# A decoder layer with 64 experts: the slot buffer zeroed in long rows, and unused slots told by a count per expert

## The edit

The zero source is no longer a buffer of 80 x 2 x 193 values with token numbers in it but 4256 columns of the expert weights' buffer on 128 partitions, cleared by GpSimd. The slot buffer is filled in one transfer of rows of 3860 values (15,440 bytes) where it was two of rows of 193 values (772 bytes); `acc1` in rows of 4256 values where it was rows of 128. The bytes stay the same. The expert weights' first loads wait for the fill. The last column of an unused slot is now zero. One matmul of the running choices against ones gives the count of each expert, and four VectorE instructions form from it, for each slot, `filled` (1 or 0) and `sink` (0 or the spare row). In each expert one copy of the token numbers becomes two instructions, number x filled + sink.

```diff
-ZROWS = 76
+ZSLOTS = SLOTS * (DIM + EXPERTS + 1) // P // 4
+ZACC = (TOKENS + CAP) * DIM // P
+    c[0:HALF, C_SLOT:C_SLOT + 2] = np.arange(HALF)[:, None] + np.arange(2)[None] * HALF
+    c[0:HALF, C_SINK:C_SINK + 2] = c[0:HALF, C_SLOT:C_SLOT + 2] + TOKENS
-        blank = sb("blank", [HALF, 2, ROW])
+        filled = sb("filled", [HALF, 2, EXPERTS])
+        sink = sb("sink", [HALF, 2, EXPERTS])
+        zeros = EWT[:, :, :].rearrange("p a b -> p (a b)")
# sync
             sp.wait_ge(s_blank, 1)
-            for h in range(2):
-                sp.dma_start(slots.rearrange("(n h p) c -> h p n c", h=2, p=HALF)[h],
-                             blank[:, h, :].unsqueeze(1).to_broadcast([HALF, EXPERTS, ROW])).then_inc(s_fill, 16)
-            rest = (TOKENS + SPARE) // ZROWS
-            sp.dma_start(acc1.rearrange("(n p) c -> p n c", p=ZROWS),
-                         blank[0:ZROWS, 0, 0:DIM].unsqueeze(1).to_broadcast([ZROWS, rest, DIM])).then_inc(s_fill, 16)
-            sp.dma_start(out[TOKENS:TOKENS + SPARE, :].rearrange("(h p) c -> p h c", h=2), blank[:, :, 0:DIM])\
+            sp.dma_start(slots.rearrange("r c -> (r c)").rearrange("(p n z) -> p n z", p=P, z=ZSLOTS),
+                         zeros[:, 0:ZSLOTS].unsqueeze(1).to_broadcast([P, 4, ZSLOTS])).then_inc(s_fill, 16)
+            sp.dma_start(acc1.rearrange("r c -> (r c)").rearrange("(p z) -> p z", p=P), zeros[:, 0:ZACC])\
+                .then_inc(s_fill, 16)
+            sp.dma_start(out[TOKENS:TOKENS + SPARE, :].rearrange("(p h) c -> p (h c)", h=2), zeros[0:HALF, 0:2 * DIM])\
                 .then_inc(s_fill, 16)
+            sp.wait_ge(s_fill, 48)
             for i in range(STEP):
                 load_expert(i, i, False)
# gpsimd
-            pool.memset(blank[:, :, :], 0.0).then_inc(s_poolc, 1)
-            pool.wait_ge(s_poolc, 2)
-            pool.iota(blank[:, :, ROW - 1:ROW].bitcast(I32), pattern=[[HALF, 2], [0, 1]], base=TOKENS,
-                      channel_multiplier=1).then_inc(s_blank, 1)
+            pool.memset(zeros[:, 0:ZACC], 0.0).then_inc(s_blank, 1)
-            pool.wait_ge(s_fill, 64)
+            pool.wait_ge(s_fill, 48)
# tensor: down3(c = 1) also waits for s_sink; before two3(1):
+            pe.wait_ge(b_mask, TILES)
+            mm(ps[:, 7, 0:EXPERTS], ones[:, :], before[:, 0, :], start=True, stop=True).then_inc(s_count, 1)
# vector, after sum3(0, 0)
+            dve.wait_ge(s_count, 1)
+            total = ps[0:HALF, 7, 0:EXPERTS]
+            for h in range(2):
+                index, spare = C[0:HALF, C_SLOT + h:C_SLOT + h + 1], C[0:HALF, C_SINK + h:C_SINK + h + 1]
+                dve.tensor_scalar(filled[:, h, :], total, index, None, ALU.is_gt)
+                last = dve.tensor_scalar(sink[:, h, :], total, index, spare, ALU.is_le, ALU.mult)
+            last.then_inc(s_sink, 1)
# vector, in each expert
-                    dve.tensor_copy(tok4[:, i, :], er[:, i, :, ROW - 1])
+                    for h in range(2):
+                        dve.scalar_tensor_tensor(tok4[:, i, h:h + 1].bitcast(I32),
+                                                 er[:, i, h, ROW - 1:ROW].bitcast(I32), filled[:, h, bass.ds(e, 1)],
+                                                 sink[:, h, bass.ds(e, 1)], ALU.mult, ALU.add)
```

More of the change, by code:

```diff
@@ L56 @@
 C_SIN = C_COS + 2 * SEQ
-C_END = C_SIN + 2 * SEQ
+C_SLOT = C_SIN + 2 * SEQ
+C_SINK = C_SLOT + 2
+C_END = C_SINK + 2
 def constants():
@@ L238, in decoder_layer @@
         s_fill = sem("s_fill")
+        s_count = sem("s_count")
+        s_sink = sem("s_sink")
         s_ready = sem("s_ready")
@@ L692, in _ @@
             pe.wait_ge(s_ffn, 2 * 16)
-            pe.wait_ge(s_poolc, 2)
+            pe.wait_ge(s_poolc, 1)
             pe.wait_ge(s_ready, 2)
@@ L701, in down3 @@
                 pe.wait_ge(d_g, 3 * c + 3)
+                if isinstance(c, int) and c == 1:
+                    pe.wait_ge(s_sink, 1)
                 if not (isinstance(c, int) and c < 2):
@@ L984, in _ @@
             dve.wait_ge(s_x0, 16)
-            dve.wait_ge(s_poolc, 2)
+            dve.wait_ge(s_poolc, 1)
             periods(dve, attend, BATCHES, 2, 4, end=BATCHES + 2)
@@ L1153, in _ @@
             sum3(TOKENS // BANK - 1, 1)
+            dve.wait_ge(s_sink, 1)
             def step(e, i, k, lo, hi):
```

## The computation

```python
def reference(x, ctx, ...):                       # x 16 x 256 x 128, ctx 16 x 1601 x 128, float32
    x = x + attn(layernorm(x))                    # causal, RoPE, one head of 128
    x = x + xattn(layernorm(x), ctx, prefix)      # 1601 context + 10 prefix keys
    return x + ffn(layernorm(x))

def ffn(hidden):                                  # T = 4096 tokens
    shared_out = _swiglu(x, shared_w1, shared_w2) # FFN = 384
    w_topk, idx_topk = top_k(softmax(x @ wg.T), 8)            # 64 experts
    ...
    rank = jnp.arange(A) - starts[se]             # place of a token among those of its expert
    valid = rank < CAPACITY                       # CAPACITY = 160
    buf = zeros((64, 160, H)).at[se, rank].set(x[st], mode='drop')
    h = einsum('ech,efh->ecf', buf, expert_w1); x1, x2 = split(h, 2)
    out = einsum('ecf,ehf->ech', x1 * silu(x2), expert_w2)
    combined = zeros((T, H)).at[st].add(where(valid, out[se, rank] * sw, 0))
    return shared_out + combined
```

## Baseline

| | |
|---|---|
| median of 3 runs | 724.7 us (723.77 to 727.51) |
| profiled execution, span | 724.9 us |
| PE busy | 602.1 us (83%) |
| DVE busy | 391.0 us (54%) |
| ACT busy | 303.8 us (42%) |
| POOL busy | 488.9 us (67%) |
| DMA | 96761 packets, 103.96 MB |
| chain that ended last | POOL 32%, PE 26%, issue 22%, DMA 8%, DVE 5% |

### One profiled run, no edit

How to read it: one execution, slowest core, us unless ns; L and a number is a source line. 1 busy time by engine, 2 the same in 40 slices (tenths; PEclk the granted TensorE clock), 3 DMA queues, 4 the chain that set the end, 5 groups by cost and what they waited for, 6 DMA issues and landing times.

```text
span 724.9 us, 14790 instructions
## 1 busy us (share of the span) xinstructions
PE 602.1 (83%) x3922; PEld 499.0 (69%) x3922; DVE 391.0 (54%) x1734; ACT 303.8 (42%) x826; POOL 488.9 (67%) x479
## 2 busy tenths in 40 slices
PE   4999969999899989986959992599888889888810
PEld 3888848788678867865735661598788778877810
DVE  3888856888788878865745331133333333333310
ACT  2656546666566656643513120133333333333300
POOL 3666522677777777777777777167777778777770
PEclk9999999999999999998998997699999999999965
DMA  8997203555555543335000110289999899999736
GB/s 257 270 204 149 85 0 121 166 170 169 165 153 169 143 126 103 96 92 178 1 1 16 30 44 1 58 227 242 222 219 227 214 217 224 222 222 215 177 24 117
DMA packets 96761, 103.96 MB, mean 143 GB/s; under 512 B 15398, under 2 KB 83623, under 8 KB 96717
## 3 DMA queue, kind: packets, MB, share of 16 engines
q1 hardware_dynamic: 71356, 88.12, 43.0%
q0 software_dynamic: 25360, 15.36, 13.9%
HBM read 77.94 MB, written 44.90 MB: 169 GB/s over the span
## 4 chain that ended last, share of the span: by engine, by line
POOL 32%; PE 26%; issue 22%; DMA 8%; DVE 5%; ACT 3%; POOLq 0%; SPq 0%; DVEq 0%; ACTq 0%
POOL slots L475 18%; PE ps L615 8%; PE ps L637 8%; POOL out L495 8%; POOL acc L495 5%; PE ps L631 4%; DMA out<-yr,tok 3%; DMA acc<-yr,tok 3%; DMA er<-slots 1%; ACT xn L787 1%; ACT pr L802 1%; PE ps L537 1%; DMA bo_all<-bo 1%; DVE X L940 1%; PE ps L562 1%
## 5 line engine op out<-in xcount | busy, mean ns | idle before, releaser
L475 POOL DMA_INDIRECT slots<-rows,idx x256 | 249.4, 974 | 94.8 <-issue 76.6
L495 POOL DMA_INDIRECT out<-yr,tok x64 | 89.4, 1397 | 46.7 <-issue 20.1
L721 PE MATMUL ps<-xeT,EWT 128*128 128x160 f32 x768 | 115.7, 300 | 0.4 <-ACT xeT L879 0.4
L637 PE MATMUL ps<-V,pT 128*128 128x128 f32 (+1 forms) x832 | 100.4, 278 | 9.6 <-ACT pT L835 9.6
L615 PE MATMUL ps<-KT,q2T 128*128 128x512 f32 (+1 forms) x256 | 104.3, 530 | 3.8 <-ACT pe L853 3.8
L721 PEld LDWEIGHTS ps<-xeT,EWT 128*128 128x128 f32 x768 | 106.3, 190 | 1.2 <-ACT xeT L879 0.6
L495 POOL DMA_INDIRECT acc<-yr,tok x64 | 89.3, 1395 | 23.3 <-issue 19.4
L637 PEld LDWEIGHTS ps<-V,pT 128*128 128x128 f32 (+1 forms) x832 | 96.9, 194 | 10.1 <-ACT pT L835 10.1
L738 PE MATMUL ps<-g,EWT 128*128 128x160 f32 x384 | 68.4, 314 | 23.6 <-DVE g L1163 23.3
L1177 DVE COPY tok<-er 80x2 f32<-80x2 f32 x64 | 12.5, 196 | 125.2 <-DMA acc<-yr,tok 63.4
L738 PEld LDWEIGHTS ps<-g,EWT 128*128 128x128 f32 x384 | 53.9, 189 | 31.4 <-DVE g L1163 31.1
(11 more groups left out here) (129 smaller groups left out, 1017.0 us busy)
## 6 DMA issues: line engine op xcount, KB each, us to landing
EWT<-ew SPq DMA_DIRECT2D x64, 576.0 KB, 4.3
KT<-ctxT SPq DMA_DIRECT2D x16, 800.5 KB
V<-ctxN SPq DMA_DIRECT2D x16, 768.0 KB
slots<-blank SPq DMA_DIRECT2D x2, 3860.0 KB
er<-slots SPq DMA_DIRECT2D x64, 120.6 KB, 3.5
slots<-rows,idx POOLq DMA_INDIRECT x256
acc<-blank SPq DMA_DIRECT2D x1, 2128.0 KB
out<-pe SPq DMA_DIRECT2D x8, 256.0 KB, 2.2
```

Of the source, the lines that this page charges most:

```text
L475: pool.indirect_dma_start(slots, bass.IndirectOffsetOnAxis(ap=idx[:, r, k:k + 1], axis=0), rows[:, r, :], None, bounds_check=last_slot, oo ...
L495: pool.indirect_dma_start(acc, bass.IndirectOffsetOnAxis(ap=tok4[:, i, h:h + 1].bitcast(I32), axis=0), yr[:, i, h, :], None, bounds_check= ...
L637: last = mm(ps[:, 6, 0:DIM], pT[0:w, o, n * P:(n + 1) * P], V[0:w, before_batch, n, :], start=(n == 0), stop=(n == KCH - 1))
L721: last = mm(ps[:, bank + p, j * CAP:(j + 1) * CAP], EWT[:, i, f0 + j * P:f0 + (j + 1) * P], xeT[:, p, :], start=True, stop=True)
```

## A guess before measuring

GpSimd was taken as the bound, by its scatters from 130 us up to the experts and by its adds in them. The kernel before's 724.7 us plus 0.3 us for all terms gave 725.0 us, range 722.3 to 728.3 us.

## Timing with the edit

Run time stayed within half a per cent, up by 0.49%.

The changed kernel takes 729.53 us (median of 20 runs, 726.95 to 732.87) where the kernel before takes 726.02 us (median of 20 runs, 723.77 to 731.48): ratio 1.0049, 95% interval 1.0034 to 1.0065. It is slower by half a per cent, about 3.5 us.

A forecast was written before the change was run, and what follows sets the result against it.

The forecast's parts named there:

- The fill: SyncE's zeroing of the buffers with long rows: may end tens of microseconds earlier, but nobody waits for it, worth 0.
- The clearing: GpSimd's clearing at the start, 386 to 4256 columns: estimated 4.6 us, ending near 6 us, hidden, 0 to +0.5 us.
- The scatters and the count: GpSimd's 256 indirect DMAs keep number and size; counting matmul and four VectorE instructions sit beside this queue: 0.
- The experts: Expert loop: GpSimd bounds with two adds of 1.397 us each expert; VectorE's extra instruction counts 0 to +1 us for 64.
- the case that all is exposed: Expert loop: two small VectorE instructions for one copy, about +0.2 us an expert, 12.5 us in all if exposed.
- The slower case: Expert loop: the copy's delay passes through the product and next add; half of 12.5 us exposed gives 731 us; slower 0.11.

## Review

### Why the prediction was wrong

The prediction said 725.0 us, within 722.3 to 728.3, and no change beyond noise. The kernel took 729.53 us against 726.02 before, ratio 1.0049 (1.0034 to 1.0065).

**The main cause.** In each expert VectorE forms the token numbers with two instructions instead of one copy, between the landing of an earlier add and its product for the next expert (gate times up projection, which TensorE's down projection waits for). With these lines alone put into the kernel before, it took 728.5 us against 724.59 of the kernel before beside it, ratio 1.005 (1.0028 to 1.0073), the whole cost of the change. With everything changed but the two instructions moved ahead of the wait for the landing, and one copy left behind it, it took 723.59 us against the same 724.59, ratio 0.999 (0.9965 to 1.0015).

**The fill: right.** It was said that nobody waits for the zeroing of the buffers. SyncE finished issuing it 61 us earlier (25.6 us for 86.7), packets fell from 96761 to 82820, and the first scatter moved from 130.00 to 129.33 us. The clearing took 3.65 us (estimate 4.6) and delayed GpSimd's first attention work by 0.4 us (4.95 us for 4.58), which was hidden.

**The scatters and the count: right.** It was said that both cost nothing. 256 scatters took 975 ns each, as before; the count's matmul took 0.19 us and the four instructions on it 0.27 and 0.33 us each, at 393 to 395 us, when GpSimd had 60 us of scatters left to issue.

**The experts: the step that failed.** The prediction took GpSimd as the bound there, and put VectorE's part at 0 to +1 us because GpSimd waited only 0.6 us for VectorE's results and VectorE idled 2 us for each expert. Both rows are right, and both answer another question. A row of waits names the last releaser. GpSimd's steps are 1.70 us at best, 215.9 us for 127 of them, and the trace of before had 228.74 us: 12.8 us in which GpSimd was held. Of these, 10.6 us stood ahead of 23 first adds of an expert, each of which started within 1.12 us of the landing of the adds two experts before, with VectorE's result ready for 1.8 us or more. After the change it was 28 such adds and 14.3 us. So GpSimd's own pace was not the bound, and the term for VectorE, 0 to +1 us, measured +3.5 us. Halving the weights' load shows what makes those landings late: with 288 KB for 576 KB an expert, the kernel before had an excess of 1.0 us for 12.8 and took 714.35 us for 726.0, and from the start of an expert's second add to VectorE's next token numbers it was 3.60 us for 4.49. And with halved loads the change itself cost nothing any more (713.53 us against 714.35). So in these runs the two instructions cost time only where the weights' load makes the adds land late. The trace shows a link in its order: the landing releases VectorE, VectorE's product releases the down projection, and SyncE issues the next weights behind it, 2.37 us after VectorE starts on the token numbers before the change and 2.52 us after it.

The Trainium skill, page "DMA: Bandwidth & Descriptors", section "SWDGE vs HWDGE vs iDMA", says that inside each DMA engine the transfers issued by GpSimd and those issued by SyncE sit in different internal queues, between which the engine goes round-robin. The trace fits this in that GpSimd's adds landed 0.9 us sooner when SyncE's loads were half as large; in which order an engine serves the two, no run here shows.

VectorE's idle time was no slack for this work: the idle time lay ahead of the landing, and the instructions were placed behind it. The same instructions in that idle time were free.

**The size.** The prediction added 0.3 us for everything, where its own terms (0 to +0.5 for the clearing, 0 to +1 for the experts) have their middle at 0.75; this is small beside the miss. An estimate of 0.2 us for each expert and 12.5 us in all was made for the case that all is exposed. The product was delayed by 0.15 us (0.40 to 0.55 us, medians), 9.6 us over 64 experts, and 3.5 us of it reached the end, a bit over a third. The slower case named in the prediction, at 731 us with a chance of 0.11, was that the delay passes from the landing through the product to the next add. It had the place and the side right. Its last step was not what the trace shows: the late adds did not wait for VectorE's result but for earlier landings.

**What stays open.** That a later weights' load meets an add in flight and so delays its landing is argued, not shown: no run moved the load alone. The traces point that way. In the median SyncE issued the weights 0.19 us ahead of the nearest second add of an expert before the change and 0.01 us behind it after. Within the kernel after, the second adds of 54 experts landed after 4.69 us on average where the nearest weights were issued behind the add (30 experts) and after 4.50 us where they were issued ahead of it (24); in the kernel before it was 4.61 us (9) and 4.42 us (45). With a single token instruction the changed kernel still took 726.74 us against 724.59 (1.0025, 1.0007 to 1.0043), though its product started as early as before, and 3.2 us more than with the pair moved ahead of the wait (723.59 us), where the product started equally early. So the product's start alone does not give the time, and the cause of that remainder is open. The load of the slot rows (the expert's 160 input rows) is delayed by the same instructions. With the pair done twice behind the wait the rows' load came another 0.26 us later and the product 0.07 us, at 729.33 us and a ratio of 1.0062 (1.0041 to 1.0082), which speaks for the product as the path but does not exclude a share of the rows.

### What to carry to other kernels

Here an engine that idled 2 us an expert had slack only ahead of its wait. For an instruction that is added, find the event that ends the idle time and ask whether the instruction must stand behind it; here moving two instructions of 0.22 us ahead of the wait was worth the whole half per cent. And compare a stage's length with the issuing engine's best pace times its steps (here 228.7 us with 215.9). Where there is an excess, the engine is being held, and another engine can lengthen the stage though no row names it as the releaser.

### What the runs showed of the hardware

Small VectorE instructions cost about the same whether they work on one or two elements a partition: the copy of 80x2 values took 166 ns (median), the sum of two 80x2 operands 157 ns, and the 80x1 instruction number x filled + sink 216 ns. The Trainium skill, page "VectorE: DVE Perf Modes", section on the TRN2 errata, says that VectorE's instructions with an SBUF source pay a fixed cost per instruction. The trace agrees as far as it goes: half the elements took no less time, though in a different operation.

SyncE's issues of the 10 MB fill lasted 65 us with rows of 772 and 512 bytes (21.45 to 86.68 us) and 3.3 us with most of the bytes in rows of 15,440 and 17,024 bytes (22.27 to 25.56 us); the bytes were the same. Of the 65 us, 29.05 were recorded for the last transfer, which has only 160 rows of 512 bytes, so that record cannot be the cost of its own rows alone. In this kernel the shorter issue was worth nothing, because SyncE's next issue came at 109.44 us before and at 108.78 us after.
